# Graph attention: one exponential per four steps, attended products four pairs behind

## The diff under test

The exponential takes four steps at a time (4000 columns) and is issued after the second step of the following four. The ring grows from 8 to 12 steps. The attended products lag four pairs, the sums are read at slot 11, the finish is at slot 13, and the statistics at slot 19. An attended product waits for the exponential that covers its pair.

```diff
-    EXPS = 8
-    LAG = 3
+    EXPS = 12
+    LAG = 4
...
-        X_T_AT, Q_K_AT, VALUES_AT, FINISH_AT, SHIFTS_AT, SUMS_AT = 15, (15, 24), 15, 10, 28, 8
+        X_T_AT, Q_K_AT, VALUES_AT, FINISH_AT, SHIFTS_AT, SUMS_AT = 15, (15, 24), 15, 13, 28, 11
...
-            def exp_pair(k, mt):
-                at = (STEPS * k + 2 * mt) % EXPS
-                both = exps[:, at:at + 2].rearrange("p g j h n -> p (g j h n)")
-                act.wait_ge(leaky_done, STEPS * k + 2 * mt + 2)
-                act.activation(both, both, ACT.Exp, scale=SCALE).then_inc(probs_ready, 1)
+            def exp_four(q):
+                four = exps[:, 4 * q % EXPS:4 * q % EXPS + 4].rearrange("p g j h n -> p (g j h n)")
+                act.wait_ge(leaky_done, 4 * q + 4)
+                act.activation(four, four, ACT.Exp, scale=SCALE).then_inc(probs_ready, 1)
...
-                        if g > 1:
-                            exp_pair(k, u // 2 - 1) if u > 1 else exp_pair(k - 1, TILES - 1)
-            exp_pair(CHUNKS - 1, TILES - 1)
+                        if u % 4 == 1 and g > 1:
+                            exp_four(g // 4 - 1)
+            exp_four(STEPS * CHUNKS // 4 - 1)
...
-            REST_AFTER, TOP_AFTER, STATISTICS_AT = 2, 25, 18
+            REST_AFTER, STATISTICS_AT = 2, 19
...
-                pe.wait_ge(probs_ready, TILES * k + mt + 1)
+                pe.wait_ge(probs_ready, (TILES * k + mt) // 2 + 1)
```

## The program it belongs to

```python
x = layernorm(x + gnn(x, adj))                     # x (8, 1500, 64), adj (8, 1500, 1500)
# gnn: 4 heads, 16 dimensions each
feats   = einsum('bnf,hfo->bhno', h, kernel)
f_self  = einsum('bnf,hfd->hbnd', h, attention_kernel)
f_other = einsum('bnf,hfd->hbdn', h, attention_kernel_2)
masked  = a * einsum('hbnd,hbdm->hbnm', f_self, f_other)
masked  = where(masked >= 0, masked, 0.2 * masked) / sqrt(16)
masked  = masked + where(a == 0, -1e9, 0)
attn    = softmax(masked) * where(a == 0, 0, 1)
out     = relu(einsum('bhnm,bhmo->bhno', attn, feats) + bias)   # then (b, n, h * 16)
```

## The kernel as it stood

| | |
|---|---|
| time, median of 3 (lowest, highest) | 1361.99 us (1358.05, 1362.11) |
| the profiled execution: its time, its span | 1357.84 us, 1356.1 us |
| PE (TensorE matmul) busy | 1200.6 us, 89% |
| ACT (ScalarE) busy | 1080.1 us, 80% |
| DVE (VectorE) busy | 801.1 us, 59% |
| POOL (GpSimd) busy | 348.1 us, 26% |
| ACT idle before the rectifier, waiting for PE's scores | 238.3 us |
| PE idle before the raw scores, waiting for the `k_stack` transfers | 66.3 us, 20 times |
| chain that ended last | PE 59%, SyncE's queue 15%, DVE 11%, ACT 6% |

### Its profile

How to read it: one execution, slowest core, us unless ns; L and a number is a source line. 1 busy time by engine, 2 the same in 40 slices (tenths; PEclk the granted TensorE clock), 3 DMA queues, 4 the chain that set the end, 5 groups by cost and what they waited for, 6 DMA issues and landing times.

```text
span 1356.1 us, 21838 instructions
## 1 busy us (share of the span) xinstructions
PE 1200.6 (89%) x8560; PEld 740.7 (55%) x8560; DVE 801.1 (59%) x1879; ACT 1080.1 (80%) x907; POOL 348.1 (26%) x482
## 2 busy tenths in 40 slices
PE   2688979998899979999799997999899997999984
PEld 1254646655565546656466564655556555666652
DVE  3856646666566645756567664666556564676600
ACT  1066959988699868988699895998869986899995
POOL 2122222242132312332132421224223231321211
PEclk9998989999899989999899997999989998999997
DMA  8470442423404333314343144143341233300000
GB/s 171 105 190 5 120 91 52 105 68 78 116 15 103 91 73 99 87 29 107 61 97 91 42 108 96 42 104 90 65 108 38 69 91 78 93 6 10 9 9 4
DMA packets 66848, 102.35 MB, mean 75 GB/s; under 512 B 47450, under 2 KB 48602, under 8 KB 66746
## 3 DMA queue, kind: packets, MB, share of 16 engines
q1 hardware_dynamic: 64216, 99.69, 31.4%
q10 hardware_dynamic: 2530, 1.28, 0.5%
HBM read 78.27 MB, written 3.07 MB: 60 GB/s over the span
## 4 chain that ended last, share of the span: by engine, by line
PE 59%; SPq 15%; DVE 11%; ACT 6%; issue 4%; POOL 2%; DMA 2%; ACTq 0%; DVEq 0%; POOLq 0%
PE turn L622 17%; PE scores L674 13%; PE attended L647 13%; PE scores L680 13%; SPq L201 8%; SPq L203 8%; DVE masked_out L462 6%; ACT exps L423 3%; ACT exps L403 2%; DVE masked_out L449 2%; DMA k_stack<-part 2%; DVE rest L498 1%; PE turn L582 1%; PE turn L616 1%; DVE masked_out L471 1%
## 5 line engine op out<-in xcount | busy, mean ns | idle before, releaser
L423 ACT ACTIVATE exps<-scores 125x1000 f32<-125x1000 f32 x576 | 572.2, 1012 | 245.1 <-PE scores L680 238.3
L462 DVE CUSTOM_DVE_ANT_0 masked_out<-turn,mask 125x1000 bf16<-125x1000 f32 x368 | 440.8, 1198 | 315.9 <-PE turn L622 309.6
L403 ACT ACTIVATE exps<-exps 125x2000 f32<-125x2000 f32 x288 | 540.9, 1879 | 0.0
L622 PE MATMUL turn<-k_stack,q_stack 96*125 96x500 bf16 x1128 | 382.9, 405 | 97.0 <-DMA k_stack<-part 66.3
L674 PE MATMUL scores<-eye_pair,mask 125*125 125x250 bf16 x2304 | 451.4, 278 | 10.9 <-ACT exps L423 7.3
L680 PE MATMUL scores<-q_stack,k_stack 108*125 108x250 bf16 x2304 | 444.1, 274 | 0.0
L674 PEld LDWEIGHTS scores<-eye_pair,mask 125*125 125x125 bf16 x2304 | 294.2, 138 | 126.3 <-issue 41.1
L647 PE MATMUL attended<-exps,values 125*32 125x500 f32 x2304 | 316.0, 621 | 3.0 <-ACT exps L403 3.0
L622 PEld LDWEIGHTS turn<-k_stack,q_stack 96*125 96x125 bf16 x1128 | 135.4, 140 | 325.2 <-issue 175.7
L680 PEld LDWEIGHTS scores<-q_stack,k_stack 108*125 108x125 bf16 x2304 | 288.6, 140 | 0.0
L471 DVE CUSTOM_DVE_ANT_0 masked_out<-turn,mask 125x500 bf16<-125x500 f32 x368 | 248.0, 674 | 67.4 <-PE turn L622 62.4
(11 more groups left out here) (54 smaller groups left out, 366.9 us busy)
## 6 DMA issues: line engine op xcount, KB each, us to landing
adj_in<-in_adj_dram SPq DMA_DIRECT2D x96, 656.2 KB
q_stack<-part SPq DMA_DIRECT2D x180, 46.9 KB, 2.1
k_stack<-part SPq DMA_DIRECT2D x180, 46.9 KB, 2.1
adj_in<-in_adj_dram SPq DMA_DIRECT2D x96, 76.2 KB
residual<-in_x_dram SPq DMA_DIRECT2D x24, 125.0 KB
out_dram<-normed SPq DMA_DIRECT2D x24, 125.0 KB
x_in<-in_x_dram SPq DMA_DIRECT2D x8, 336.0 KB
q_stack<-shift_rows SPq DMA_DIRECT2D x24, 46.9 KB
```

The lines of the kernel that those rows point to most:

```text
L403: act.activation(both, both, ACT.Exp, scale=SCALE).then_inc(probs_ready, 1)
L423: act.activation(exps[:, g % EXPS].rearrange("p j h n -> p j (h n)"), scores[:, g % 2, :, 0:CHUNK], ACT.Prelu, alpha=SLOPE).then_inc(leaky ...
L462: ve.tensor_tensor_reduce(out=masked_out[:, 0, 0:2 * CHUNK].rearrange("p (a m) -> p a m", a=2), in0=wide[0:TILE, :, 0:CHUNK], in1=mask[:, ...
L622: return pe.matmul(into, q_stack[0:PARTS, par(k), h, n0:n0 + TILE], k_stack[0:PARTS, par(k), h, a * CHUNK:(a + 1) * CHUNK], start=True, st ...
```

## Expected

It took TensorE (29.44 of 30 us busy) and ScalarE to bound ordinary stretches, and the stack transfers behind the finish once per graph; 1362 + 28 + 2 - 5 = 1387 us, taken as 1385, range 1366 to 1395.

## Timing with the edit

Change in run time: +2.2%.

The changed kernel takes 1391.54 us (median of 4, 1388.66 to 1394.08) against 1362.03 us before; the ratio is 1.0223, 95% interval 1.0196 to 1.0251. The profiled execution took 1391.47 us with a span of 1389.7 us and a mean granted clock of 0.949.

A forecast was written before the change was run, and what follows sets the result against it.

The forecast's parts named there:

- The stall grows with the later finish: Once per graph: finish one pair later, stack transfers still 37.8 us behind it, about 4.1 us in each of seven graphs, +28 us.
- The shifted slots cost nothing elsewhere: Outside the stall and the end: the prediction's sum had no term for the shifted sums and finish.
- Two score buffers carry TensorE over the longer exponential: Ordinary stretches: TensorE has two pairs of attended products and raw scores to do during an exponential of 3.6 us.
- some 5 us of ScalarE's saving reach the end: Ordinary stretches: TensorE is the busier engine, so only some 5 us of ScalarE's 21 us would count, -5 us.
- the tail: End of the kernel: waits for a four-step exponential instead of a two-step one, and one more pair of products, about +2 us.
- The saving: On ScalarE: 144 activations removed, fixed part estimated at 0.145 us each, 21 us in all.
- The strongest way to the other side: Ordinary stretches: both engines close gaps, 0.15 us for each of 288 pairs, 43 us, about 1349 us; chance of faster 0.09.

## Afterwards

### Why the prediction was right on the time and wrong in a step

**What sets the measured outcome.** Of the 29.5 us (1362.0 to 1391.5), about 20 us are the exponential over four steps, an unbroken block on ScalarE in which no rectifier empties a score buffer: with the lag, the ring and the shifted slots, but the two-step exponential, the kernel took 1371.0 us. The other 9 to 10 us are the later finish: moved from slot 10 to 13 alone it gave 1372.7 us, against 1361.3 us of the kernel before in the same rounds.

**The stall grows with the later finish: right, and somewhat smaller than forecast.** The prediction said that the stack transfers hang on the finish, that a finish one pair later starts them one pair later, and that this costs 4.1 us in seven graphs, 28 us. The transfers still took 33 us from the first one to the raw scores, and TensorE's wait for them rose from 54.7 to 68.2 us, the one wait at the start of the kernel left out. With the transfers freed from the finish, by issuing them ahead of the residual load, the kernel before took 1272.4 us and the one with the lag and slots 1259.5 us, instead of 1361.3 and 1371.0 us. So the dependence is worth 88.9 us in the first and 111.5 us in the second, and the later finish costs 22.6 us through it, 3.2 us per graph where 4.1 were forecast. In the stretch that holds the stall it costs what was forecast: measured there from finish to finish, the dependence is worth 12.2 us per graph in the kernel before and 16.4 us with the shifted slots, about 4 us more. The rest is that in the kernel before the stall also lengthens the stretch from the first chunk of a graph to the second (51.6 us, and 50.8 us when it is freed), and with the shifted slots it doesn't (51.1 us in both); why is not known.

**The shifted slots cost nothing elsewhere: wrong by omission.** The sum had no term for them. Freed of the stall, the lag, ring and shifted slots together gained 12.9 us (1272.4 to 1259.5). So the later finish came out at 22.6 - 12.9 = 9.7 us. In the freed kernels it shows from finish to finish, 48.7 to 47.4 us from the second chunk to the third and 48.1 to 47.0 us from the third to the next graph's first; from the first to the second it is a loss of 0.3 us (50.8 to 51.1). The 47.0 us stand also in the kernel with the finish alone moved, so they come with its place and not with the lag. One possible reason is that the slots kept for the finish (13 to 15) now overlap those kept for the projections (15 to 17), which leaves one more slot for raw scores; that was argued from the code and not isolated.

**Two score buffers carry TensorE over the longer exponential, and some 5 us of ScalarE's saving reach the end: the step that failed.** The prediction put the block itself at nothing, and with 5 us of saving and 2 us for the tail, which no run measured by itself, the long exponential at -3 us; it measured +20.5 us, and +22.8 us when the stacks were freed. During 3.53 us without a rectifier TensorE can fill two buffers and do one pair's attended products, and then it stands: its weight loads for the scores waited 106 times, 71.8 us, for a buffer, against 37 times, 37.4 us, with the two-step exponential. Afterwards both buffers come free close together, and ScalarE waits for TensorE: its waits for scores rose from 254.4 to 290.3 us. The prediction asked whether the work of a pair fills the block on average. It is the order that decides: the next scores may only start when the first buffer behind the block is empty. With the exponential issued as two instructions back to back, the kernel took 1405.3 us, 34 us more than with the two-step exponentials apart (1371.0 us); so it is the block, and not the length of one instruction. Nor can it be much that the signal comes late: the weight loads for the attended products waited only 2 us more (7.9 to 9.9 us).

**The saving was mis-sized too, in its size per instruction and in what reaches the end.** From the mean durations (1012 ns for 1000 columns, 1879 ns for 2000) the prediction took 0.145 us as saved per removed activation, 21 us, and some 5 us of it at the end. The first duration is that of the rectifier, which reads PSUM, and the second that of the exponential in SBUF, so their difference is not the fixed part of one kind of instruction. Neither do records of activations back to back give it, since they overlap: in the kernel with lag and slots a two-step exponential lasted 1.94 us by its record (start 1308.13), but the rectifier behind it started 1.76 us after it; in the changed kernel that distance is 3.42 us (1319.70 to 1323.12). Twice 1.76 less 3.42 is 0.10 us. With the block kept and only its instruction split in two, ScalarE was busy 1076.7 us instead of 1063.6, 13.1 us or 0.09 us for each of 144 instructions, and the kernel took 13.7 us more. So the merging by itself is worth some 14 us at the end, more than the 5 us forecast, and the block that comes with it takes away 34 us. The Trainium skill (Perfetto Trace Analysis, Optimizing Scalar/DVE Operations) states an overhead of about 93 ns per ScalarE instruction on SBUF, and that the latency in a profile shows about twice this because the write acknowledgement overlaps the next instruction. The measured 0.09 to 0.10 us agrees with the 93 ns, and the difference of the mean records, 2 x 1879 - 3532 = 226 ns, is somewhat above twice as much.

**Why the time fell in the range all the same.** Forecast: +28 for the stall, +2 for the tail, -5 for the saving, 25 us in all, hence 1385 to 1387. Measured: +22.6, -12.9 and +20.5, the last made of some +34 for the block and some -14 for the merging. Their sum of 30.2 us is 0.7 us above the 29.5, as the kernel before took 1361.3 us in the rounds of the experiments and 1362.0 us beside the changed one. The errors of -5, -13 and +23 us largely cancelled. The direction and the mechanism of the stall were forecast from the rows; but the later finish gives only 10 of the 29.5 us, the other 20 come from what was forecast as a small gain, and the closeness of the total is luck.

**The strongest way to the other side** was that the long exponential would let both engines close their gaps, for 1349 us. The merging did give some 14 us, but its block did the reverse of closing gaps: both engines' waits for each other grew.

### What to carry to other kernels

Merging instructions on an engine that also empties a shallow ring of buffers takes away fixed cost and adds a time in which no buffer comes free; compare that block with the work the producer can do before it needs a buffer again, in program order, and not with the average load. Here the merging gave some 14 us and the block took some 34. Take the cost of a removed instruction from start to start of neighbours, not from the lengths of records that overlap. Before moving an event to a later slot, look at what stands behind it in a queue: here a residual load that waited for the finish held back 48 transfers that did not need it, and putting them ahead was worth 89 us, three times what the change under study moved.

### What the runs showed of the hardware

Back-to-back activations overlap in their records by some 0.2 us (a record of 1.94 us, the next start after 1.76 us), so the sums of a page's groups overstate what a change saves: the exponentials and the rectifiers together fell by 43.1 us (1113.1 to 1070.0), and ScalarE's busy time by 16.5 us. What an instruction cost beyond its columns in such a row of neighbours was 0.09 us (13.1 us for 144 instructions).

A stack transfer took SyncE's queue about 0.63 us to issue (starts of 653.76, 654.40 and 655.03 us), so the 48 of a graph took 31 us of the 33 us from the first one to the raw scores, and the last needed 2.15 us to land.

The granted clock followed TensorE's idle time. In the window of the stall it was 0.89 with 21.81 us busy of 30, and 0.83 with 19.29 us busy; over the whole span it was 0.959 before and 0.949 after, and 0.992 in all three kernels without the stall. In the chain of the kernel after, two score products take 0.22 us ahead of the stall and 0.42 us right behind it:

```profile
642.51 0.22 PE scores L673 x2
...
687.88 0.42 PE scores L673 x2
```

So part of what the freed transfers gave, and part of what the longer stall cost, is TensorE's clock between its levels of 1.2 and 2.4 GHz; how much of the time it is was not measured by itself.
